# Attention score products on half the TensorE rows, two key blocks at a time

## The chip, the core and the metric

The kernel runs on one core of one Trainium2 chip. A core has TensorE (PE, with the weight loads PEld shown apart), VectorE (DVE), ScalarE (ACT), GpSimd (POOL), SyncE (SP, which here only issues DMAs), and 16 DMA engines. The metric is the device time of one execution in microseconds, as the median of several runs; lower is better.

## What is computed

`x` is 4096 x 256, `adj` 4096 x 4096 of zeros and ones; there are 8 heads with keys of 64. Every head attends over all 4096 nodes, with the entries where `adj` is zero masked away; the heads' outputs are projected, summed, added to `x` and normalised.

```python
adj = jnp.maximum(adjacency_matrix, jnp.eye(n))
keys, queries, values = (einsum('nj,hjk->hnk', x, W) for W in (Wks, Wqs, Wvs))
atts = jnp.einsum('hqk,hmk->hqm', queries, keys) / key_dim ** 0.5
atts = softmax(atts - 1e+16 * (1.0 - adj)[None], axis=-1)
y = jnp.einsum('hqm,hmk,hko->qo', atts, values, Wo)
out = layernorm(x + y)
```

## The kernel before

Two phases follow each other. `projections` makes keys, queries and values of all heads and stores them in HBM; each is held as a high part (fp32r) and a low part (bf16), so that products of two such numbers keep nearly fp32 precision. `attention` does the rest.

**Rounds.** Attention works in 64 rounds (`ROUNDS`): 4 pairs of heads times 16 groups of 256 queries (`G`, two blocks of 128). A round has 32 steps (`RS`), 16 for each head `h` of the pair. A step makes one score tile: 128 queries of one block `b` against 512 keys (`S_W`, one PSUM bank), in `ps_s`, a ring of two banks. It is one product of high parts (`scores`, L652), with `q_sb[h]` as weights and `k_sb` streamed, and two of 256 columns that add high times low and low times high (`cross`, L660). The keys of both heads lie one above the other in `k_sb` (64 partitions each) and so do the queries; `q_sb[h]` is zero in the 64 rows of the other head, which is why the product over all 128 rows gives one head's scores. GpSimd writes those zeros once, and `q_cleared` tells of it.

**What follows a score tile.** VectorE adds the mask and takes the row's extreme (`mask_tile`, L820: it reads `ps_s`, writes `row`). When a row of 8 tiles is complete, `row_extreme` (L828) gives the shift for the exponential, and ScalarE runs it over 1024 keys at a time (`exp_tile`, L748). TensorE then transposes 128 x 128 pieces of the result into `ps_t` (`turn`, L673, four to a step, a ring of four banks), ScalarE copies them out as the high part (`high_part`, L756), VectorE subtracts to get the low part (`low_part`, L834), and TensorE multiplies both by the values (`high_times_v`, L688, and `low_times_v`, L696, two products each to a step) into `ps_oy`. Once per head and round come the products with Wo (`times_wo`, L706) and ScalarE's scaling of them; GpSimd adds them to the running total and makes the masks of later rounds (L110).

**The order** is written out by hand. On every engine a list of steps is unrolled for 32 steps, and the loop runs over rounds. A piece of work of tile t stands at step t plus a fixed lag: 19 steps (`LAG`) for transposing and for both parts, 21 (`HIGH_LAG`) and 22 (`PV_LAG`) for the products with the values. TensorE's instructions of one step in a row are: the score product (L652); transpose and cross product by turns, twice; transpose and low product by turns, twice; then the two high products. `scores` of tile m waits until tile m-2 has been masked (semaphore `masked`), since it writes the same bank. VectorE does one mask tile and one low part in each step. `high_part` of tile t waits for `pv_done` of tile t-4.

**Loads.** `load_q` brings the next round's queries for one head (SP queue, three DMAs); every 16 rounds `load_k` brings the next pair's keys in eight blocks, each when the last tile that reads it has been scored.

Of the kernel before, what the change touches and what calls it, by code (L numbers as in the profile page):

```python
# [32 lines left out]
P = 128  # L33
# [13 lines left out]
class Shared:  # L47

    def __init__(self, nc, ctx, N):  # L50
# [10 lines left out]
        self.k_sb = sb("k_sb", [P, N], F32R)  # L61
# [7 lines left out]
        self.k_in = [sem(f"k_in{c}") for c in range(N // BANK)]  # L69
# [63 lines left out]
def projections(nc, sh, x, adj, wk, wq, wv, q_scr, qx_scr, k_scr, kx_scr, v_scr, vb_scr):  # L133
# [10 lines left out]
    with ExitStack() as ctx:  # L144
# [26 lines left out]
        q_cleared = sem("q_cleared")  # L171
# [13 lines left out]
        def stores(s, tiles):  # L185

            return sum(16 * (5 if t == 0 else 3) for t in range(s, tiles, RING))
# [4 lines left out]
        def _(pool):  # L192
# [5 lines left out]
            for h in range(2):  # L198
                nc.gpsimd.memset(sh.q_sb[h][:].bitcast(F32), 0.0).then_inc(q_cleared, 1)
# [12 lines left out]
        def _(sp):  # L212
# [8 lines left out]
            def store_high(t, n):  # L221

                sp.sem_inc(sp_held, 1)
                if t == 0:
                    to = sh.k_sb[:, bass.ts(n, BANK)].bitcast(F32)
                else:
                    to = (k_scr, q_scr)[t % 2][t // 2, :, bass.ts(n, BANK)]
                sp.dma_start(to, high[t % RING][:].bitcast(F32)).then_inc(stored[t % RING], 16)
# [12 lines left out]
            def chunk(r, u):  # L241
                n = 2 * r + u

                for kind, t in in_turn(TILES, CB):
                    if kind == "qk":
                        sp.wait_ge(high_done, n * TILES + (t + 1))
                        store_high(t, n)
# [21 lines left out]
            sp.wait_ge(q_cleared, 2)  # L269
# [13 lines left out]
            for c in range(CHUNKS):  # L283
                sp.sem_inc(sh.k_in[c], 16)

        @block.tensor
        def _(pe):
            pe.wait_ge(ident_done, 1)
            pe.wait_ge(q_cleared, 2)
# [132 lines left out]
def attention(nc, sh, x, adj, wo, q_scr, qx_scr, k_scr, kx_scr, v_scr, vb_scr, y_scr, out):  # L422
# [20 lines left out]
    TRING = 4  # L443
    TILES = 2 * S_UNIT
# [8 lines left out]
    with ExitStack() as ctx:  # L453
# [10 lines left out]
        low = [sb(f"low_w{s}", [P, 2, G], BF16) for s in range(TRING)]  # L464
# [30 lines left out]
        low_done = sem("low_w_done")  # L495
        pv_done = sem("pv_done")
# [20 lines left out]
        def _(sp):  # L517
# [5 lines left out]
            def load_k(i, p):  # L523

                for c in range(S_ROW):
                    sp.wait_ge(scored, TILES * i + (S_UNIT + S_ROW + c + 1))
                    sp.sem_inc(sp_held, 1)
                    sp.dma_start(k_sb[:, c * S_W:(c + 1) * S_W].bitcast(F32), k_scr[p, :, c * S_W:(c + 1) * S_W])\
                        .then_inc(k_in[c], 16)
# [5 lines left out]
            def ahead(i, p, g, new_v=False, new_k=False):  # L535
# [4 lines left out]
                for h in range(2):  # L540
# [5 lines left out]
                    if new_k and h == 1:  # L546
                        load_k(i, p)
# [90 lines left out]
        def _(pe):  # L638
            def scores(i, s):

                h, j = s // STEPS, s % STEPS
                b, c = j // S_ROW, j % S_ROW
                if j == 0:

                    pe.wait_ge(qk_in[h], 48 * i + 32 * (i // GROUPS) + (48 + 32))
                if h == 0 and b == 0:

                    pe.wait_ge(k_in[c], 16 * (i // GROUPS) + 16)
# [17 lines left out]
            def turn(i, t, k, b):  # L666
# [3 lines left out]
                if j % (STEPS // E_ROW) == 0 and k == 0 and b == 0:  # L670

                    pe.wait_ge(exp_done, EXPS * i + (h * E_UNIT + E_ROW + c + 1))
                last = nc.tensor.transpose(ps_t[t % T_RING][:, k, b * P:(b + 1) * P],  # L673
# [4 lines left out]
            def high_times_v(i, t):  # L678
# [8 lines left out]
                for k in range(2):  # L687
                    nc.tensor.matmul(ps_oy[h][:, 0, :], v_sb[h][:, 2 * j + k, :], high[t % TRING][:, k, :],  # L688
                                     start=(j == 0 and k == 0), stop=False)

            def low_times_v(i, t, k):
# [4 lines left out]
                last = nc.tensor.matmul(ps_oy[h][:, 0, :], vb_sb[h][:, 2 * j + k, :], low[t % TRING][:, k, :],  # L696
# [45 lines left out]
        def _(act):  # L742
# [67 lines left out]
        def _(dve):  # L810
# [20 lines left out]
            def low_part(i, t):  # L831

                dve.wait_ge(high_done, RS * i + (t + 1))  # L833
                nc.vector.tensor_tensor(low[t % TRING][:], ps_t[t % T_RING][:], high[t % TRING][:].bitcast(F32),  # L834
# [100 lines left out]
```

## Time and profile before

| | us |
|---|---|
| median of 3 runs | 3185.64 (3183.53 to 3185.89) |
| the profiled execution, its own time | 3183.28 |
| its span, first to last instruction | 3181.7 |
| TensorE busy | 3097.7 (97%) |
| VectorE busy | 2718.2 (85%) |
| ScalarE busy | 2523.0 (79%) |
| GpSimd busy | 966.8 (30%) |

The first 231 us are the projections, the rest is attention. Busy times are sums over the span; overlapping records of one engine count once.
### The profile page before, as it was taken

To read this page: it belongs to the slowest core of one execution; us is meant where nothing else is said; L and a number is where in the kernel's file an instruction comes from. 1 tells how busy PE (TensorE), PEld (TensorE's weight loads), DVE (VectorE), ACT (ScalarE), POOL (GpSimd) and SP (SyncE) were. 2 spreads that over 40 slices of the span, in tenths; PEclk is the share of its full clock that TensorE was granted. 3 is DMA by queue.
4 is the path that set the end of the run, shared out by engine and by line. 5 is a ranking of instruction groups with operands and counts; after the bars stand their busy time and mean duration, and the time that the engine had idled before them with its cause. 6 is when DMAs were issued, how large, how long until landed. Compare 5 with 4: busy or idle time off the path is not lost.

```text
span 3181.7 us, 80779 instructions
## 1 busy us (share of the span) xinstructions
PE 3097.7 (97%) x23488; PEld 2679.7 (84%) x23488; DVE 2718.2 (85%) x6872; ACT 2523.0 (79%) x4729; POOL 966.8 (30%) x945
## 2 busy tenths in 40 slices
PE   8869999999999999999999999999999999999998
PEld 3328888888888888888888888888888888888887
DVE  4439898989898989898989999998989888888886
ACT  5537888888888888888888888888888888888887
POOL 0013223322332233223322333233323433433432
PEclk9979999999999999999999999999999999999999
DMA  9995333223344333223335332233236323323320
GB/s 275 315 310 186 115 112 124 95 108 112 124 144 191 112 124 109 97 109 124 116 127 204 125 120 86 107 125 124 82 125 240 112 89 112 120 81 112 120 82 17
DMA packets 162526, 422.46 MB, mean 133 GB/s; under 512 B 23488, under 2 KB 106432, under 8 KB 126912
## 3 DMA queue, kind: packets, MB, share of 16 engines
q1 hardware_dynamic: 151104, 384.36, 34.1%
q0 software_dynamic: 11392, 37.76, 3.4%
q8 instruction: 11, 0.18, 0.0%
q14 instruction: 19, 0.16, 0.0%
HBM read 346.55 MB, written 71.30 MB: 131 GB/s over the span
## 4 chain that ended last, share of the span: by engine, by line
PE 78%; issue 8%; ACT 4%; DVE 2%; DVEq 1%; POOL 0%; ACTq 0%; POOLq 0%
PE ps_t L673 24%; PE ps_s L652 14%; PE ps_s L660 12%; PE ps_oy L696 12%; PE ps_oy L688 12%; PE ps_oy L706 3%; ACT high_w L756 2%; ACT row L748 1%; DVE rinv L843 1%; DVE row L820 0%; DVE ext L820 0%; DVE low_w L834 0%; ACT L756 0%; DVEq L818 0%; DVEq L833 0%
## 5 line engine op out<-in xcount | busy, mean ns | idle before, releaser
L673 PE MATMUL ps_t<-ident,row 128*128 128x128 f32 x8192 | 1890.8, 272 | 1.6 <-ACT row L748 1.6
L834 DVE TENSOR_TENSOR low_w<-ps_t,high_w 128x512 bf16<-128x512 f32 x2048 | 1412.0, 690 | 288.0 <-ACT high_w L756 263.3
L756 ACT CAST high_w<-ps_t 128x512 fp32r<-128x512 f32 x2048 | 1183.1, 586 | 511.5 <-PE ps_t L673 428.7
L820 DVE CUSTOM_DVE_ANT_0 row<-ps_s,mask 128x512 f32<-128x512 f32 x2048 | 1394.9, 681 | 38.6 <-PE ps_s L660 21.0
L748 ACT ACTIVATE row<-row,nmax 128x1024 f32<-128x1024 f32 x1024 | 1186.7, 1159 | 28.6 <-DVE nmax L828 28.6
L673 PEld LDWEIGHTS ps_t<-ident,row 128*128 128x128 f32 x8192 | 1142.7, 140 | 77.7 <-ACT row L748 1.8
L110 POOL TENSOR_SCALAR mask<-stage 128x2048 bf16<-128x2048 f32 x256 | 481.4, 1892 | 1786.1 <-DVE ext L820 1659.3
L696 PE MATMUL ps_oy<-low_w,vb_sb 128*128 128x256 bf16 x4096 | 1005.1, 273 | 0.1
L660 PE MATMUL ps_s<-kx_sb,qx_sb 128*128 128x256 bf16 x4096 | 1002.3, 272 | 0.0
L688 PE MATMUL ps_oy<-high_w,v_sb 128*128 128x256 f32 x4096 | 986.0, 322 | 0.4 <-ACT high_w L756 0.4
L652 PE MATMUL ps_s<-k_sb,q_sb 128*128 128x512 f32 x2048 | 853.5, 417 | 39.4 <-PEq L144 17.9
L688 PEld LDWEIGHTS ps_oy<-high_w,v_sb 128*128 128x128 f32 x4096 | 618.5, 191 | 24.3 <-ACT high_w L756 0.9
L660 PEld LDWEIGHTS ps_s<-kx_sb,qx_sb 128*128 128x128 bf16 x4096 | 393.2, 96 | 164.9 <-issue 3.7
L652 PEld LDWEIGHTS ps_s<-k_sb,q_sb 128*128 128x128 f32 x2048 | 385.2, 188 | 85.3 <-DVE ext L820 60.2
L696 PEld LDWEIGHTS ps_oy<-low_w,vb_sb 128*128 128x128 bf16 x4096 | 400.5, 98 | 0.6 <-DVE low_w L834 0.3
L748 ACT ACTIVATION_READ_ACCUMULATOR row<-row,nmax 128x1 f32 x1024 | 203.1, 198 | 0.0
L588 POOL TENSOR_TENSOR total<-total,y_sb 128x512 f32<-128x512 f32 x128 | 164.2, 1283 | 42.4 <-ACT y_sb L771 34.9
L820 DVE DVE_READ_ACCUMULATOR2_ANT ext<- 128x1 f32 x2048 | 170.9, 83 | 0.0
L706 PE MATMUL ps_oy<-wo_sb,o_sb 128*128 (+1 forms) x512 | 131.3, 378 | 0.7 <-ACT o_sb L761 0.7
L407 DVE SCALAR_TENSOR_TENSOR low<-ps_p,high 128x512 bf16<-128x512 f32 x64 | 44.3, 692 | 94.5 <-ACT short L372 94.5
L771 ACT ACTIVATE y_sb<-ps_oy,rinv 128x256 f32<-128x256 f32 x256 | 108.3, 479 | 1.3 <-PE ps_oy L706 1.3
L370 ACT ACTIVATE high<-ps_p 128x512 fp32r<-128x512 f32 x64 | 38.2, 597 | 86.5 <-PE ps_p L330 33.1
(46 smaller groups left out, 1013.6 us busy)
## 6 DMA issues: line engine op xcount, KB each, us to landing
stage<-in_adj_dram SPq DMA_DIRECT2D x256, 1024.0 KB, 7.0
v_scr<-v_hl SPq DMA_DIRECT2D x32, 512.0 KB, 3.6
v_sb<-v_scr SPq DMA_DIRECT2D x8, 2048.0 KB, 11.9
y_scr<-total POOLq DMA_DIRECT2D x48, 256.0 KB, 2.6
total<-y_scr POOLq DMA_DIRECT2D x48, 256.0 KB, 7.0
q_scr<-high SPq DMA_DIRECT2D x32, 256.0 KB, 2.5
vb_scr<-v_bf SPq DMA_DIRECT2D x8, 1024.0 KB, 6.7
q_sb<-q_scr SPq DMA_DIRECT2D x128, 64.0 KB, 2.3
```

Source lines behind the costliest of these rows:

```text
L110: nc.gpsimd.tensor_scalar(sh.mask[b][:, k * half:(k + 1) * half], stage_of(sh, b, k)[:], -1.0, -BIG, ALU.add, ALU.mult).then_inc(sh.half_m ...
L588: nc.gpsimd.tensor_tensor(total[:], total[:], y_sb[h][:], ALU.add).then_inc(summed, 1)
L652: nc.tensor.matmul(ps_s[s % S_RING][:], q_sb[h][:, b * P:(b + 1) * P], k_sb[:, c * S_W:(c + 1) * S_W], start=True, stop=False)
L660: last = nc.tensor.matmul(ps_s[s % S_RING][:, k * part:(k + 1) * part], qx_sb[h][:, b * P:(b + 1) * P], kx_sb[h][:, c * S_W + k * part:c * ...
L673: last = nc.tensor.transpose(ps_t[t % T_RING][:, k, b * P:(b + 1) * P], row[h][b][:, (2 * j + k) * P:(2 * j + k + 1) * P], ident[:])
L688: nc.tensor.matmul(ps_oy[h][:, 0, :], v_sb[h][:, 2 * j + k, :], high[t % TRING][:, k, :], start=(j == 0 and k == 0), stop=False)
L696: last = nc.tensor.matmul(ps_oy[h][:, 0, :], vb_sb[h][:, 2 * j + k, :], low[t % TRING][:, k, :], start=False, stop=(j == STEPS - 1 and k = ...
L706: last = nc.tensor.matmul(ps_oy[h][:, b, :], o_sb[h][:, b * P:(b + 1) * P], wo_sb[:, bass.ds(2 * (i // GROUPS) + h, 1), :].rearrange("p a ...
L748: nc.scalar.activation(tile, tile, ACT.Exp, bias=nmax[:, h, b:b + 1], scale=-1.0, accum_out=sums[:, h, b, c:c + 1]).then_inc(exp_done, 1)
L756: nc.scalar.copy(high[t % TRING][:], ps_t[t % T_RING][:]).then_inc(high_done, 1)
L820: nc.vector.tensor_tensor_reduce(row[h][b][:, c * S_W:(c + 1) * S_W], ps_s[m % S_RING][:], mask[b][:, c * S_W:(c + 1) * S_W], 1.0, 3e38, A ...
L834: nc.vector.tensor_tensor(low[t % TRING][:], ps_t[t % T_RING][:], high[t % TRING][:].bitcast(F32), ALU.subtract).then_inc(low_done, 1)
```

## The change

Two score tiles, of key blocks 2c and 2c+1, are made together. `k_sb` becomes one tile for each head: of every two key blocks one lies on partitions 0 to 63, the other on 64 to 127. `q_sb[h]` holds the head's 64 rows twice, above and below, without zeros. At each even step `scores` issues two products of 64 rows, one in each half, into the two banks of `ps_s`; it waits until all tiles before it have been masked. All four cross products follow in the even step and all four low products in the odd one, between the transposes as before. VectorE does two mask tiles and then two low parts in the even step and none in the odd one. `row_extreme` now comes behind those low parts. `high_part` waits for its own semaphore of the high products (`high_used`) and for `low_done`; `turn` waits for `low_done` of four tiles before, and `low_part` for `pv_done` of four tiles before. Queries are loaded twice (one DMA more for each head and round), keys in two DMAs for each block pair, and the zeroing of `q_sb` goes.

TensorE, last step of the loop body: before, and after the last two steps of the loop body (L656 is the score product, L664 cross, L680 transpose, L695 high and L704 low product).

```order
L652 MATMUL ps_s<-k_sb,q_sb 128x512
L673 MATMUL ps_t<-ident,row 128x128
L660 MATMUL ps_s<-kx_sb,qx_sb 128x256
L673 MATMUL ps_t<-ident,row 128x128
L660 MATMUL ps_s<-kx_sb,qx_sb 128x256
L673 MATMUL ps_t<-ident,row 128x128
L696 MATMUL ps_oy<-low_w,vb_sb 128x256
L673 MATMUL ps_t<-ident,row 128x128
L696 MATMUL ps_oy<-low_w,vb_sb 128x256
L688 MATMUL ps_oy<-high_w,v_sb 128x256 x2
```

Of the changed kernel, the same engine, the even step with the beginning of the odd one.

```order
L656 MATMUL ps_s<-k_sb,q_sb 128x512 x2
L680 MATMUL ps_t<-ident,row 128x128
L664 MATMUL ps_s<-kx_sb,qx_sb 128x256
L680 MATMUL ps_t<-ident,row 128x128
L664 MATMUL ps_s<-kx_sb,qx_sb 128x256
L680 MATMUL ps_t<-ident,row 128x128
L664 MATMUL ps_s<-kx_sb,qx_sb 128x256
L680 MATMUL ps_t<-ident,row 128x128
L664 MATMUL ps_s<-kx_sb,qx_sb 128x256
L695 MATMUL ps_oy<-high_w,v_sb 128x256 x2
L680 MATMUL ps_t<-ident,row 128x128
L704 MATMUL ps_oy<-low_w,vb_sb 128x256
```

One score product stood ahead of each step's transposes; now two stand ahead of every second step's, and the odd step begins with a transpose.

VectorE, in the first steps of the loop body before (L820 mask tile with the reading of its extreme, L834 low part).

```order
L820 ISA row,ext<-ps_s,mask 128x512
L820 ISA ext 128x1
L833 ISA
L834 TENSOR_TENSOR low_w<-ps_t,high_w 128x512
L818 REGISTER_ALU
L820 ISA row,ext<-ps_s,mask 128x512
L820 ISA ext 128x1
```

And of the changed kernel at the same place (L829 mask tile, L846 low part).

```order
L829 ISA row,ext<-ps_s,mask 128x512
L829 ISA ext 128x1
L827 REGISTER_ALU
L829 ISA row,ext<-ps_s,mask 128x512
L829 ISA ext 128x1
L842 ISA
L845 REGISTER_ALU
L846 TENSOR_TENSOR low_w<-ps_t,high_w 128x512
L842 REGISTER_ALU
L845 REGISTER_ALU
L846 TENSOR_TENSOR low_w<-ps_t,high_w 128x512
```

Mask tile and low part stood by turns; now two of the one kind stand ahead of two of the other, with a wait more for each low part.

The core of the diff:

```diff
-        self.k_sb = sb("k_sb", [P, N], F32R)
+        self.k_sb = [sb(f"k_sb{h}", [P, N // 2], F32R) for h in range(2)]
...
-    sp.dma_start(sh.q_sb[h][own, :].bitcast(F32), q_scr[p, own, cols]).then_inc(sh.qk_in[h], 16)
     for s in range(2):
+        sp.dma_start(sh.q_sb[h][s * DK:(s + 1) * DK, :].bitcast(F32), q_scr[p, own, cols]).then_inc(sh.qk_in[h], 16)
...
-                if due(TILES * i + s + 1 - S_RING):
-                    pe.wait_ge(masked, TILES * i + (s + 1 - S_RING))
-                nc.tensor.matmul(ps_s[s % S_RING][:], q_sb[h][:, b * P:(b + 1) * P], k_sb[:, c * S_W:(c + 1) * S_W],
-                                 start=True, stop=False)
+                if due(TILES * i + s):
+                    pe.wait_ge(masked, TILES * i + s)
+                for u in range(2):
+                    half = slice(u * DK, (u + 1) * DK)
+                    nc.tensor.matmul(ps_s[u][:], q_sb[h][half, b * P:(b + 1) * P],
+                                     k_sb[h][half, c * S_W:(c + 1) * S_W], start=True, stop=False)
...
-                    if scoring:
+                    if s % 2 == 0 and scoring:
                         scores(i, s)
-                    for k in range(2):
-                        lagged(turn, LAG, i, s, scoring, 0, k)
-                        if scoring:
-                            cross(i, s, k)
-                    for k in range(2):
-                        lagged(turn, LAG, i, s, scoring, 1, k)
-                        lagged(low_times_v, PV_LAG, i, s, scoring, k)
+                    for u in range(2):
+                        for k in range(2):
+                            lagged(turn, LAG, i, s, scoring, u, k)
+                            if s % 2 == 1:
+                                lagged(low_times_v, PV_LAG + 1 - u, i, s, scoring, k)
+                            elif scoring:
+                                cross(i, s + u, k)
                     lagged(high_times_v, HIGH_LAG, i, s, scoring)
...
-                    act.wait_ge(pv_done, RS * i + (t + 1 - TRING))
+                    act.wait_ge(high_used, RS * i + (t + 1 - TRING))
+                    act.wait_ge(low_done, RS * i + (t + 1 - TRING))
...
+                if due(RS * i + t + 1 - LOW_RING):
+                    dve.wait_ge(pv_done, RS * i + (t + 1 - LOW_RING))
...
-                    if scoring:
+                    if scoring and s % 2 == 0:
                         mask_tile(i, s)
-                    if s >= LAG and scoring:
-                        low_part(i, s - LAG)
-                    elif s < LAG and due(i):
-                        low_part(i - 1, s - LAG + RS)
+                        mask_tile(i, s + 1)
+                    for t in (s - 1 - LAG, s - LAG) if s % 2 == 0 else ():
+                        if t >= 0 and scoring:
+                            low_part(i, t)
+                        elif t < 0 and due(i):
+                            low_part(i - 1, t + RS)
```

## Rows read from the trace of the kernel before

**Rows 1.** The page: busy us, share of the span, and instructions of each engine.

```profile
PE 3097.7 (97%) x23488; PEld 2679.7 (84%) x23488; DVE 2718.2 (85%) x6872; ACT 2523.0 (79%) x4729; POOL 966.8 (30%) x945
```

**Rows 2.** Stretches (start:end, length), busy by engine with record counts, clock, DMA share, GB/s.

```profile
300.00:2300.00 2000.00, 1995.51 (x15908) 1789.28 (x15906) 1803.54 (x4596) 1636.31 (x3094) 639.90 (x623) 1.00 0.33 121
2500.00:3100.00 600.00, 588.05 (x4584) 519.34 (x4582) 529.44 (x1387) 505.31 (x928) 210.06 (x200) 1.00 0.29 102
```

**Rows 3.** Groups by line on VectorE, from 300 to 2300 us: busy us, mean ns, idle before.

```profile
L834 DVE TENSOR_TENSOR low_w<-ps_t,high_w 128x512 bf16<-128x512 f32 x1414 | 975.4, 690 | 184.0 <-ACT high_w L756 165.5
L820 DVE CUSTOM_DVE_ANT_0 row<-ps_s,mask 128x512 f32<-128x512 f32 x1414 | 963.6, 681 | 12.9
```

**Rows 4.** Timeline of TensorE's matmuls over one step: start us, length us, what, count.

```profile
1600.80 0.39 PE L652 MATMUL ps_s<-k_sb,q_sb 128*128 128x512 f32 x1
1601.03 0.27 PE L673 MATMUL ps_t<-ident,row 128*128 128x128 f32 x1
1601.14 0.27 PE L660 MATMUL ps_s<-kx_sb,qx_sb 128*128 128x256 bf16 x1
...
1601.36 0.27 PE L660 MATMUL ps_s<-kx_sb,qx_sb 128*128 128x256 bf16 x1
...
1601.68 0.27 PE L673 MATMUL ps_t<-ident,row 128*128 128x128 f32 x1
1601.79 0.27 PE L696 MATMUL ps_oy<-low_w,vb_sb 128*128 128x256 bf16 x1
1601.82 0.48 PE L688 MATMUL ps_oy<-high_w,v_sb 128*128 128x256 f32 x2
1602.14 0.39 PE L652 MATMUL ps_s<-k_sb,q_sb 128*128 128x512 f32 x1
```

**Rows 5.** Timeline of TensorE's weight loads over the end of that step.

```profile
1601.68 0.10 PEld L696 LDWEIGHTS ps_oy<-low_w,vb_sb 128*128 128x128 bf16 x1
1601.79 0.30 PEld L688 LDWEIGHTS ps_oy<-high_w,v_sb 128*128 128x128 f32 x2
1602.02 0.19 PEld L652 LDWEIGHTS ps_s<-k_sb,q_sb 128*128 128x128 f32 x1
1602.16 0.14 PEld L673 LDWEIGHTS ps_t<-ident,row 128*128 128x128 f32 x1
```

**Rows 6.** Timeline of TensorE around the products with Wo.

```profile
1000.07 0.27 PE L696 MATMUL ps_oy<-low_w,vb_sb 128*128 128x256 bf16 x1
...
1000.42 1.02 PE L706 MATMUL ps_oy<-wo_sb,o_sb 128*128 x4
...
1001.52 0.27 PE L673 MATMUL ps_t<-ident,row 128*128 128x128 f32 x1
```

**Rows 7.** Timeline of VectorE.

```profile
1602.15 0.15 DVE L828 TENSOR_REDUCE nmax<-ext 128x1 f32<-128x8 f32 x1
1602.22 0.68 DVE L820 CUSTOM_DVE_ANT_0 row<-ps_s,mask 128x512 f32<-128x512 f32 x1
...
1602.83 0.69 DVE L834 TENSOR_TENSOR low_w<-ps_t,high_w 128x512 bf16<-128x512 f32 x1
1603.43 0.68 DVE L820 CUSTOM_DVE_ANT_0 row<-ps_s,mask 128x512 f32<-128x512 f32 x1
```

**Rows 8.** Timeline of ScalarE.

```profile
1601.99 0.59 ACT L756 CAST high_w<-ps_t 128x512 fp32r<-128x512 f32 x1 [0.48 <-PE ps_t L673]
1602.47 1.15 ACT L748 ACTIVATE row<-row,nmax 128x1024 f32<-128x1024 f32 x1
...
1603.62 0.57 ACT L756 CAST high_w<-ps_t 128x512 fp32r<-128x512 f32 x1
```

**Rows 9.** Waits from 300 to 2300 us: us in total, times, longest.

```profile
PEld ps_s L652 <- DVE ext L820: 22.4, 89, 0.3
```

**Rows 10.** The page, DMA issues: count, KB each, us from issue to landing.

```profile
q_sb<-q_scr SPq DMA_DIRECT2D x128, 64.0 KB, 2.3
```

More of the change, by code:

```diff
@@ L68, in __init__ @@
         self.qk_in = [sem(f"qk_in{h}") for h in range(2)]
-        self.k_in = [sem(f"k_in{c}") for c in range(N // BANK)]
+        self.k_in = [[sem(f"k_in{h}{c}") for c in range(N // BANK // 2)] for h in range(2)]
         self.adj_in = [[sem(f"adj_in{b}{k}") for k in range(HALVES)] for b in range(QB)]
@@ L185, in stores @@
         def stores(s, tiles):
-            return sum(16 * (5 if t == 0 else 3) for t in range(s, tiles, RING))
+            return sum(16 * (6 if t == 0 else 3) for t in range(s, tiles, RING))
         block = ctx.enter_context(nc.Block())
@@ L219, in _, with store_high @@
             adj_rows = adj.rearrange("(g b p) n -> g b p n", b=QB, p=P)
-            def store_high(t, n):
+            def store_high(t, r, u):
                 sp.sem_inc(sp_held, 1)
                 if t == 0:
-                    to = sh.k_sb[:, bass.ts(n, BANK)].bitcast(F32)
-                else:
-                    to = (k_scr, q_scr)[t % 2][t // 2, :, bass.ts(n, BANK)]
-                sp.dma_start(to, high[t % RING][:].bitcast(F32)).then_inc(stored[t % RING], 16)
+                    for hh in range(2):
+                        sp.dma_start(sh.k_sb[hh][u * DK:(u + 1) * DK, bass.ts(r, BANK)].bitcast(F32),
+                                     high[0][hh * DK:(hh + 1) * DK, :].bitcast(F32)).then_inc(stored[0], 16)
+                else:
+                    sp.dma_start((k_scr, q_scr)[t % 2][t // 2, :, bass.ts(2 * r + u, BANK)],
+                                 high[t % RING][:].bitcast(F32)).then_inc(stored[t % RING], 16)
             def store_cross(t, part, n, src):
@@ L282, in _ @@
                 sp.sem_inc(sh.qk_in[h], 32)
-            for c in range(CHUNKS):
-                sp.sem_inc(sh.k_in[c], 16)
+            for h in range(2):
+                for c in range(CHUNKS // 2):
+                    sp.sem_inc(sh.k_in[h][c], 32)
         @block.tensor
@@ L443, in attention @@
     TRING = 4
+    LOW_RING = 4
     TILES = 2 * S_UNIT
@@ L463, in attention @@
         high = [sb(f"high_w{s}", [P, 2, G], F32R) for s in range(TRING)]
-        low = [sb(f"low_w{s}", [P, 2, G], BF16) for s in range(TRING)]
+        low = [sb(f"low_w{s}", [P, 2, G], BF16) for s in range(LOW_RING)]
         wo_sb = sb("wo_sb", [P, H, O])
@@ L495, in attention @@
         low_done = sem("low_w_done")
+        high_used = sem("high_used")
         pv_done = sem("pv_done")
@@ L544, in ahead @@
                         load_v(p, h)
-                    if new_k and h == 1:
-                        load_k(i, p)
+                    if new_k:
+                        load_k(i, p, h)
                     sp.wait_ge(scored, TILES * i + (h + 1) * S_UNIT)
@@ L672, in turn @@
                     pe.wait_ge(exp_done, EXPS * i + (h * E_UNIT + E_ROW + c + 1))
+                if k == 0 and b == 0 and due(RS * i + t + 1 - T_RING):
+                    pe.wait_ge(low_done, RS * i + (t + 1 - T_RING))
                 last = nc.tensor.transpose(ps_t[t % T_RING][:, k, b * P:(b + 1) * P],
@@ L687, in high_times_v @@
                 for k in range(2):
-                    nc.tensor.matmul(ps_oy[h][:, 0, :], v_sb[h][:, 2 * j + k, :], high[t % TRING][:, k, :],
-                                     start=(j == 0 and k == 0), stop=False)
+                    last = nc.tensor.matmul(ps_oy[h][:, 0, :], v_sb[h][:, 2 * j + k, :], high[t % TRING][:, k, :],
+                                            start=(j == 0 and k == 0), stop=False)
+                last.then_inc(high_used, 1)
             def low_times_v(i, t, k):
@@ L695, in low_times_v @@
                     pe.wait_ge(low_done, RS * i + (t + 1))
-                last = nc.tensor.matmul(ps_oy[h][:, 0, :], vb_sb[h][:, 2 * j + k, :], low[t % TRING][:, k, :],
+                last = nc.tensor.matmul(ps_oy[h][:, 0, :], vb_sb[h][:, 2 * j + k, :], low[t % LOW_RING][:, k, :],
                                         start=False, stop=(j == STEPS - 1 and k == 1))
@@ L833, in low_part @@
                 dve.wait_ge(high_done, RS * i + (t + 1))
-                nc.vector.tensor_tensor(low[t % TRING][:], ps_t[t % T_RING][:], high[t % TRING][:].bitcast(F32),
+                if due(RS * i + t + 1 - LOW_RING):
+                    dve.wait_ge(pv_done, RS * i + (t + 1 - LOW_RING))
+                nc.vector.tensor_tensor(low[t % LOW_RING][:], ps_t[t % T_RING][:], high[t % TRING][:].bitcast(F32),
                                         ALU.subtract).then_inc(low_done, 1)
```

27 lines of the change are left out of this document (12 added, 15 removed).

## The prediction, made before the changed kernel was run

> **What bounds the kernel now.** I read the busy shares of the page first, then the stretches, then the order of single instructions, since a busy share says who is full and only the order says what a matmul costs. TensorE is busy 97% of the span, VectorE 85%, ScalarE 79% [rows 1]. In the stretch from 300 to 2300 us TensorE is busy 1995.5 of 2000 us at full clock, the 2.4 GHz level, VectorE 1803.5 (90%), ScalarE 1636.3 (82%), and the DMA engines a third [rows 2]. So TensorE is the bound, and there is a second engine close behind it. In this stretch VectorE masks 1414 tiles, one for each step [rows 3]: 2000 / 1414 = 1.414 us a step, 45.3 us a round of 32 steps.
>
> TensorE's order within a step shows where that goes. From the score product's start to the next one's is 1602.14 - 1600.80 = 1.34 us. The product of 512 columns takes .23 us until the transpose behind it starts; a transpose takes .11 until the cross product behind it, though it streams only 128 columns; from the last low product to the next score product is .35, which is .11 for the low product and .12 for each of the two high ones [rows 4]. Beside this runs the chain of weight loads: one load in each slot, .11 apart, and .23 for the two of the high products, so about .115 each [rows 5]. Every matmul here has a load of its own, and the loads run one after the other, one slot ahead of their matmuls. That is the second thing to see: a transpose can't be done in less than .11 because the next load takes that long. TensorE has two chains, streaming and loading, and the score product is the place where streaming (.23) is longer than loading (.11).
>
> The Wo products add, twice a round, 1001.52 - 1000.07 = 1.45 us where a step without them takes .35 + .23 = .58, so .87 each [rows 4, 6]. 32 x 1.34 + 2 x .87 = 44.6; the rest up to 45.3 is short waits, of which waiting for a masked bank is 22.4 us over 2000, .5 us a round [rows 9].
>
> **What the change takes from TensorE.** Per pair of steps the score products and the slots around them cost 2 x (.12 for the last high product + .23) = .70 us before. After, there is one last high product ahead of the pair of score products (.12), the pair itself, and in the odd step a last high product directly ahead of a transpose (.12). What the pair costs isn't in the trace: no record of before uses fewer than 128 rows. Its bounds from both sides:
>
> - Both products start together: .23, what one costs today. Sum .12 + .23 + .12 = .47, a gain of .23 for each pair.
> - They share the streaming but their two loads follow one another, as all loads do now: the second product starts one load, .11, after the first, and the transpose behind waits for its end. .34, sum .58, a gain of .12.
> - They run one after the other: .46, sum .70, nothing gained.
> - Going from 128 rows to 64 and back empties the array first: a cost on top, below.
>
> I take the second, since the rows show loads .11 apart without exception and nothing that lets two go at once [rows 5]. The other twenty matmuls of the pair keep their number and columns: eight transposes, four cross, four low and four high products. They only change places, in slots of .11 whichever of them is the neighbour. 64 rounds x 16 pairs = 1024 pairs x .12 = 123 us. Against the profiled execution's 3183.3 us this gives 3060; the median of the runs stands 2.4 above that execution, so 3062.
>
> The page "TensorE: Matmul & The Clock Gate" of the Trainium skill (Part 2, on LDWEIGHTS) says that a load's time goes with its columns and not with its rows. By that a load of 64 rows is not shorter, which is what the second case assumes. No row of before shows a load of 64 rows.
>
> **What hides the rest.** VectorE's work is unchanged in amount: from mask to low part .61, from low part to mask .60 [rows 7], 32 x 1.21 = 38.7 us a round, and four reductions for the extremes and four small ones for the sums, of .07 (start to next start) to .15 each, so 39.3 to 39.9. The stretch gives 1803.5 / 2000 x 45.3 = 40.8 as an upper bound, records' overlaps and tails included [rows 2]. TensorE after would need 45.3 - 16 x .12 = 43.3, so VectorE still has 2.5 us or more a round. ScalarE needs 1636.3 / 2000 x 45.3 = 37.0 [rows 2], and has 6.
>
> The pairing sets a new wait: both products wait for all earlier tiles to be masked, where before the bank of two tiles ago was enough; behind it on TensorE stands everything. I follow one pair from the first score product at 0: the first transpose at .34, the last cross product of the first tile .33 later at .67, its record .27 long and the handover .04 (ScalarE starts at 1601.99 after a transpose from 1601.68 of .27) [rows 4, 8], so the first tile can be masked from .98, the second from 1.59 (a mask tile's .61) to 2.27, and with .04 the next pair may start from 2.31. TensorE comes there at 2 x 1.34 - .12 = 2.56. So .25 are left. VectorE's two low parts lie behind the masks and take 1.20, up to 3.40, or .84 in the next pair, ahead of .98. The small reductions, .07 to .15 for one and up to .45 where three meet, use up most of the .25 a few times a round; the waiting of .5 us a round [rows 9] should stay about that. If this cover went, each .1 us of lateness in each pair would cost 102 us.
>
> ScalarE's high part and VectorE's low part get waits more, but for things a full pair of steps older: `high_part` of tile t waits for tile t-4, whose high products stand two steps before the transposes of t. An exponential (1.15 from start to the next high part) lies between two high parts [rows 8]: the high part of an odd tile is due when its transposes end, at about 1.1 us of the pair, and its low part at 2.8, so a delay of one exponential is hidden. The low products of the odd step read tiles whose low parts ended at .84 of this pair, and come at 1.3 or later. `row_extreme` moves behind two low parts, .6 us later than now; its exponential starts at the next step's place in the order, behind a high part that isn't due before 1.1, so nothing waits.
>
> **Loads and the first phase.** One query load of 64 KB more for each head and round, 2.3 us to land [rows 10], with half a round ahead of its use. Keys are loaded earlier than now, in the same bytes. In the projections one more DMA for each of 8 key blocks, on a queue of some hundred: I count 0 to 5 us for it, and nothing in the sum. The last 16 rounds, with the normalisation, have TensorE busy 588 of 600 us [rows 2]; 2% of them, some 14 us, are waits of the other engines and stay.
>
> **Rivals.**
>
> Both start together. Then TensorE needs 45.3 - 16 x .23 = 41.6 us a round, against VectorE's 39.3 to 40.8, so VectorE is at 94 to 98% and the masks come in time with .2 us to spare or less; I add .4 to .8 us a round of waits, so 42.0 to 42.4, a gain of 2.9 to 3.3 x 64 = 186 to 211 us: 2973 to 3000, say 2990. For it speaks that the two halves share no rows and no bank. Against it: nothing in the trace loads two sets of weights at once. The page "TensorE: Matmul & The Clock Gate" (Part 3) of the Trainium skill states for products packed into separate row groups that they start about 4 ns apart. By that page this rival would be the outcome; here no run shows it yet.
>
> Slower: TensorE empties at each change between 128 and 64 rows, twice a pair, 2048 times in all. The two high products' records end at 1601.82 + .48 = 1602.30; the second one's slot began .12 before 1602.14, at 1602.02, so it is .28 long where its slot is .12 [rows 4]: .16 is what a matmul is still on its way when the next could begin. If each change waits for that, it costs 2 x .16 = .32 a pair against a gain of .23 at best: .09 x 1024 = 92 us slower, 3278. If the load too can only begin then, another .19 (the score product's load record [rows 5]) is open each time: .70 against .23, 481 us slower, about 3667. The point from which this decides is .115 us for a change. If a change costs only about .055, this rival with both starting together gives the forecast's time from another cause. The page "TensorEngine Tiling (Array Packing)" of the Trainium skill (Key Properties) says that changing the tiling mode, not just the tile, drains TensorE. No row of before holds such a change; by this rule, with the array's drain taken from the rows, the time would be the 3278 of this rival.
>
> The change doesn't do what it says: the two products run one after the other, .70 a pair as before, and the added waits and loads cost between nothing and a few us: 3185, within 10 either way. The trace can't exclude it.
>
> A late VectorE holds the pair back: the two mask tiles end after TensorE's arrival. By the working above .25 us are spare; only if two mask tiles in a row cost much more than 2 x .61, which the trace shows by turns only, does it decide. .1 us more each would leave .05, and give back perhaps 20 us.
>
> **How the numbers follow.** Forecast (shared streaming, one load or an equal bubble lost, 3010 to 3110): .35. Together (2960 to 3010): .26. Partly lost to changes or late masks (3110 to 3179): .07. No change, one after the other (3179 to 3192): .05. Slower by emptied arrays: .27, half of it below 3290. Faster by over 0.2%, which is about what a measurement of this kernel can tell: .67; same .05; slower .28. A range from 2965 to 3290 leaves out .14 above and some .03 below.
>
> **What would show it.** The score product's two records start .11 apart (forecast), under .02 apart (together), .23 apart (no change); from the second to the transpose .23, and from the last high product to the first score product .12. More than that at either edge is the change of rows, .28 or more where the array empties. Per round 43.3 us, and a pair of steps 2.56. Waits for masked tiles should stay near .5 us a round, VectorE's busy share in the middle stretch rise to 94%, ScalarE's to 86%. A gap ahead of mask tiles instead of ahead of low parts, or TensorE idle for VectorE several us a round, would say that the cover was wrong.

## The result, and the profile after

| | before | after |
|---|---|---|
| median, us | 3185.1 | 3269.1 (3267.5 to 3269.8) |
| ratio, 95% interval | | 1.0264 (1.0246 to 1.0281) |
| span of the profiled execution | 3181.7 | 3267.1 |

The change makes the kernel 84 us slower. The page and the stretches of the changed kernel, in the columns of [rows 1, 2]:

```profile
PE 3169.9 (97%) x23488; PEld 2548.6 (78%) x23488; DVE 2728.1 (84%) x6872; ACT 2526.3 (77%) x4729; POOL 966.2 (30%) x943
300.00:2300.00 2000.00, 2000.00 (x15509) 1656.59 (x15508) 1763.16 (x4482) 1598.47 (x3018) 618.43 (x602) 1.00 0.34 120
```

TensorE is still the bound, at full clock, while the loads' busy share falls from 84 to 78% and VectorE, which should have risen to 94% of this stretch, stands at 88%. Nobody got busier; TensorE got longer for the same count of matmuls.

Where, its timeline shows (start us, length us, what), at the edge of an odd and an even step, to hold against [rows 4]:

```profile
1602.40 0.27 PE L704 MATMUL ps_oy<-low_w,vb_sb 128*128 128x256 bf16 x1
1602.43 0.48 PE L695 MATMUL ps_oy<-high_w,v_sb 128*128 128x256 f32 x2
1602.84 0.50 PE L656 MATMUL ps_s<-k_sb,q_sb 64*128 64x512 f32 x2
1603.26 0.33 PE L680 MATMUL ps_t<-ident,row 128*128 128x128 f32 x1
1603.43 0.27 PE L664 MATMUL ps_s<-kx_sb,qx_sb 128*128 128x256 bf16 x1
1603.54 0.27 PE L680 MATMUL ps_t<-ident,row 128*128 128x128 f32 x1
```

And its weight loads there, to hold against [rows 5]:

```profile
1602.40 0.30 PEld L695 LDWEIGHTS ps_oy<-high_w,v_sb 128*128 128x128 f32 x2
1602.83 0.19 PEld L656 LDWEIGHTS ps_s<-k_sb,q_sb 64*128 64x128 f32 x2
1603.26 0.14 PEld L680 LDWEIGHTS ps_t<-ident,row 128*128 128x128 f32 x1 [0.24 <-issue]
1603.27 0.15 PEld L664 LDWEIGHTS ps_s<-kx_sb,qx_sb 128*128 128x128 bf16 x1
```

Two things are to be seen. First, the two score products run side by side, loads included: both loads together take .19 us and both products .50, no more than one (the starts are 3 ns apart in the records). Second, nothing is loaded ahead across the edge. Before, the score product's load began when the last high product began; here it begins at 1602.83, .21 us after the last high product's slot began (1602.84 - .21 = 1602.63), where the slot is .12. Then the next 128-row load begins only at 1603.26, with .24 us idle on the load side and nobody to blame ("issue"), so from the pair to the transpose are .42 where one product takes .23; and from the transpose to the cross product are .17 where it is .11. The change of rows costs .09 + .19 + .055 = .34 us a pair, running side by side saves .235: a loss of .10, 1024 times.

The .19 has two parts. The score product's record is .50 long where it was .39 [rows 4]: at an edge a record begins with its matmul's load (1602.83 and 1602.84), not, as the description of the records above has it, when the matmul begins to stream. So .10 of the .19 is the pair's own load, which nothing hides now, and .09 is a wait like the one ahead of the pair. The two edges are then alike: a wait of .09, and behind it an open load that costs .10 for the pair and .055 for the transpose. Both waits end at the same point, .07 us before the end of the last matmul's record (the ends, modelled, are at 1602.905 for the high product and 1603.332 for the pair): that holds at every edge from 300 to 2300 us to within .01.

By the starts of the score products the whole difference of 85.4 us in span splits up: attention begins 6.2 us later (236.9 against 230.8), the very first round takes 48.3 instead of 34.6 (13.6), the other 63 rounds give 64 (46.43 against 45.27 us in the middle), and 1.6 come at the end. So 20 of the 85 are not in the steady rounds. In a middle round the edges cost 16 x .105 = 1.7, of which .5 come back, since before .5 us a round were lost to masked banks [rows 9] and now nothing is: the second mask tile of a pair ends .11 us or more, mostly .13 to .21, ahead of the next pair's loads.

### The profile page after: what moved, and what is told of

Same layout as the page of the kernel before. It is cut to its first block, busy times and chain, and to the rows that moved or that the text cites. A ratio compares the mean times of both kernels' runs of the same rounds, so it can differ in the third digit from the quotient of the medians.

```text
span 3267.1 us, 83671 instructions
## 1 busy us (share of the span) xinstructions
PE 3169.9 (97%) x23488; PEld 2548.6 (78%) x23488; DVE 2728.1 (84%) x6872; ACT 2526.3 (77%) x4729; POOL 966.2 (30%) x943
## 4 chain that ended last, share of the span: by engine, by line
PE 89%; issue 2%; ACT 1%; DVE 1%; DVEq 0%; POOL 0%; ACTq 0%; POOLq 0%
PE ps_t L680 31%; PE ps_oy L695 14%; PE ps_s L664 14%; PE ps_s L656 13%; PE ps_oy L704 13%; PE ps_oy L714 3%; ACT L785 1%; DVE row L829 0%; ACT row L756 0%; ACT std L785 0%; ACT high_w L765 0%; DVE ext L829 0%; POOL total L601 0%; ACTq L814 0%; DVEq L905 0%
## 5 line engine op out<-in xcount | busy, mean ns | idle before, releaser
L680 PE MATMUL ps_t<-ident,row 128*128 128x128 f32 x8192 | 1952.1, 279 | 2.5 <-ACT row L756 1.9
L829 DVE CUSTOM_DVE_ANT_0 row<-ps_s,mask 128x512 f32<-128x512 f32 x2048 | 1334.1, 689 | 380.3 <-PE ps_s L664 362.4
L680 PEld LDWEIGHTS ps_t<-ident,row 128*128 128x128 f32 x8192 | 1147.2, 140 | 320.5 <-DVE low_w L846 207.7
L846 DVE TENSOR_TENSOR low_w<-ps_t,high_w 128x512 bf16<-128x512 f32 x2048 | 1315.0, 683 | 7.5 <-ACT high_w L765 7.1
L695 PE MATMUL ps_oy<-high_w,v_sb 128*128 128x256 f32 x4096 | 981.2, 321 | 0.1
L664 PE MATMUL ps_s<-kx_sb,qx_sb 128*128 128x256 bf16 x4096 | 952.2, 274 | 0.0
L704 PE MATMUL ps_oy<-low_w,vb_sb 128*128 128x256 bf16 x4096 | 947.6, 272 | 0.0
L695 PEld LDWEIGHTS ps_oy<-high_w,v_sb 128*128 128x128 f32 x4096 | 618.7, 191 | 23.7 <-ACT high_w L765 0.7
L656 PE MATMUL ps_s<-k_sb,q_sb 64*128 64x512 f32 x2048 | 512.9, 498 | 47.7 <-DVE ext L829 29.5
L664 PEld LDWEIGHTS ps_s<-kx_sb,qx_sb 128*128 128x128 bf16 x4096 | 457.5, 112 | 5.6 <-issue 4.4
L704 PEld LDWEIGHTS ps_oy<-low_w,vb_sb 128*128 128x128 bf16 x4096 | 397.2, 97 | 0.5 <-DVE low_w L846 0.3
L656 PEld LDWEIGHTS ps_s<-k_sb,q_sb 64*128 64x128 f32 x2048 | 192.0, 184 | 213.9 <-issue 70.1
L829 DVE DVE_READ_ACCUMULATOR2_ANT ext<- 128x1 f32 x2048 | 170.7, 83 | 0.0
```

The source lines that it names most:

```text
L656: nc.tensor.matmul(ps_s[u][:], q_sb[h][half, b * P:(b + 1) * P], k_sb[h][half, c * S_W:(c + 1) * S_W], start=True, stop=False)
L664: last = nc.tensor.matmul(ps_s[s % S_RING][:, k * part:(k + 1) * part], qx_sb[h][:, b * P:(b + 1) * P], kx_sb[h][:, c * S_W + k * part:c * ...
L695: last = nc.tensor.matmul(ps_oy[h][:, 0, :], v_sb[h][:, 2 * j + k, :], high[t % TRING][:, k, :], start=(j == 0 and k == 0), stop=False)
L829: nc.vector.tensor_tensor_reduce(row[h][b][:, c * S_W:(c + 1) * S_W], ps_s[m % S_RING][:], mask[b][:, c * S_W:(c + 1) * S_W], 1.0, 3e38, A ...
L846: nc.vector.tensor_tensor(low[t % LOW_RING][:], ps_t[t % T_RING][:], high[t % TRING][:].bitcast(F32), ALU.subtract).then_inc(low_done, 1)
```

## Experiments

The eleven runs are told in the order of the question. Ratios are to the kernel before on the same chip.

### Is it the pairing or the change of rows?

**pairs_128**

```diff
-                    nc.tensor.matmul(ps_s[u][:], q_sb[h][half, b * P:(b + 1) * P],
-                                     k_sb[h][half, c * S_W:(c + 1) * S_W], start=True, stop=False)
+                    nc.tensor.matmul(ps_s[u][:], q_sb[h][u][:, b * P:(b + 1) * P],
+                                     k_sb[h][:, c * S_W:(c + 1) * S_W], start=True, stop=False)
```

> The changed kernel with its order, its waits and its key layout, but each score product over all 128 rows: q_sb exists twice for each head, with zeros in the other half, as weights for the lower or the upper key block. The change of rows is gone, and so is the running side by side. Theory A (changing between 128 and 64 rows costs .34 us a pair, .09 ahead of the products, .19 behind them up to the transpose, .055 from that to the cross product): the pair costs .12 + 2 x .23 + .12 = .70 us again, so about 3185, or down to 3155 if the waits for masked banks of the kernel before (.5 us a round) go with the pairing. Rival B (the pairing itself is what costs, by the later masks, the wait for both banks or the new wait for low parts ahead of the transposes): stays at 3265 or rises above it, since .23 us of streaming comes on top.

Measured: 3220.1, ratio 1.011 (1.009 to 1.013). With the gain from running side by side gone too, it is 49 us faster than the changed kernel, so the 64 rows are a net loss by themselves. But it is 35 above the kernel before, not 0 to 30 below: pairing costs something too. VectorE's timeline shows one half of it:

```profile
1604.24 0.69 DVE L834 CUSTOM_DVE_ANT_0 row<-ps_s,mask 128x512 f32<-128x512 f32 x1 [0.21 <-PE ps_s L669]
1604.86 0.08 DVE L834 DVE_READ_ACCUMULATOR2_ANT ext<- 128x1 f32 x1
1604.86 0.69 DVE L834 CUSTOM_DVE_ANT_0 row<-ps_s,mask 128x512 f32<-128x512 f32 x1
1605.47 0.08 DVE L834 DVE_READ_ACCUMULATOR2_ANT ext<- 128x1 f32 x1
1605.47 1.28 DVE L851 TENSOR_TENSOR low_w<-ps_t,high_w 128x512 bf16<-128x512 f32 x2
```

And the weight loads of TensorE after it:

```profile
1605.32 0.30 PEld L700 LDWEIGHTS ps_oy<-high_w,v_sb 128*128 128x128 f32 x2
1605.61 0.30 PEld L661 LDWEIGHTS ps_s<-k_sb,q_sb 128*128 128x128 f32 x2
```

The second mask tile ends at 1604.86 + .69 = 1605.55, and the pair's first load starts .06 later, at 1605.61. It could have started at 1605.55, with the last high product. The load begins .06 after the mask's end in 87% of the pairs from 300 to 2300 us, so the loop over VectorE is the bound there by some .05 us. A middle round takes 45.58, .3 more than before; the rest is the first round (50.3) and the later begin.

**single_64**

```diff
+                own = slice(h * DK, (h + 1) * DK)
-                nc.tensor.matmul(ps_s[s % S_RING][:], q_sb[h][:, b * P:(b + 1) * P], k_sb[:, c * S_W:(c + 1) * S_W],
+                nc.tensor.matmul(ps_s[s % S_RING][:], q_sb[h][own, b * P:(b + 1) * P], k_sb[own, c * S_W:(c + 1) * S_W],
```

> The kernel before, in its old order, with one edit: the score product reads only the 64 rows of its own head, of weights and of keys, and leaves out the zeros. The result is the same. TensorE changes rows 2 x 2048 times, twice as often as in the changed kernel, and nothing runs side by side. Theory A: .34 us more for each step, 2048 x .34 = 696, so about 3880. Rival B (pairing costs, the change of rows does not): 3185.

Measured: 3827.6, ratio 1.202 (1.200 to 1.204), 643 us more, for reading half the rows and computing the same. That is .314 a step (.326 in a middle round, 55.70 against 45.27). TensorE, as above:

```profile
1602.55 0.48 PE L689 MATMUL ps_oy<-high_w,v_sb 128*128 128x256 f32 x2
1602.96 0.50 PE L653 MATMUL ps_s<-k_sb,q_sb 64*128 64x512 f32 x1
1603.38 0.33 PE L674 MATMUL ps_t<-ident,row 128*128 128x128 f32 x1
1603.55 0.27 PE L661 MATMUL ps_s<-kx_sb,qx_sb 128*128 128x256 bf16 x1
```

The same .42 and .17, with a single product and no pair in the program. It makes hardly a difference whether the product is on the lower half (first head, .428 from it to the transpose) or the upper (second, .423).

**single_64_h0**

```diff
+                own = slice(h * DK, (h + 1) * DK) if h == 0 else slice(0, P)
```

> The kernel before, with score products of 64 rows for the first head of each pair of heads only (half the steps), the second head's over all 128 rows. Theory A (a fixed price for each change of rows): half of what all 2048 products cost, 643 / 2 = 321 us on top of 3185, 3506. If part of the price of that run came from something that all steps share (a bound that moved to another engine), it isn't half: under 3450 or over 3560.

Measured: 3496.8, ratio 1.098 (1.096 to 1.099), 312 us more, .305 for each of the 1024 products, and .326 for each in a middle round (50.49 us), as in single_64. The price goes with the number of changes.

### Is running side by side worth what it should be?

**same_half** (both products on the lower half)

```diff
-                    half = slice(u * DK, (u + 1) * DK)
+                    half = slice(0, DK)
```

> The changed kernel, but both products of a pair use the lower 64 rows, so the second computes with the first one's keys and its scores are not the reference's. The changes of rows are as many as in the changed kernel; only the running side by side is gone. Theory A: the second starts .23 us after the first, 1024 x .23 = 236 on top of 3269, about 3505. Rival C (the two products side by side slow each other, so that the pairing gains little): under 3400.

Measured: 3509.8, ratio 1.102 (1.100 to 1.104), 241 above the changed kernel, .235 a pair. The two products are now .73 us together instead of .50, and the transpose comes .66 after the first instead of .42:

```profile
1601.69 0.73 PE L656 MATMUL ps_s<-k_sb,q_sb 64*128 64x512 f32 x2
1602.35 0.33 PE L680 MATMUL ps_t<-ident,row 128*128 128x128 f32 x1
```

```profile
1601.69 0.29 PEld L656 LDWEIGHTS ps_s<-k_sb,q_sb 64*128 64x128 f32 x2
```

This run also takes the price apart. The two loads follow one another again (.29 for both instead of .19), and the second is made ahead. From the first product's start to the second's are .34: .23 of streaming and .11 of the first load, which nothing hid. From the second's start to the transpose are .32: .23 of streaming and .09 of waiting.

**one_product**

```diff
-                for u in range(2):
+                for u in range(1):
```

> The changed kernel without the second product of a pair; the odd tile's scores are made of its cross products alone, so the scores are not the reference's. Theory A (the second product is free, loads included; the price is all in the change of rows): within 5 us of the changed kernel, 3264 to 3274, and the .42 us from the product to the transpose stays. Rival C (two at once slow each other): faster by up to .19 x 1024 = 195, about 3075.

Measured: 3267.0, ratio 1.026 (1.024 to 1.028). The second product is free to within 2 us of 3269, and a middle round is 46.43 us in both. The whole of its streaming and of its load is hidden; the slowing is all in the edges.

### What do the edges cost, and what do they depend on?

**turn_last**

```diff
+                            if end:
+                                lagged(high_times_v, HIGH_LAG, i, s, scoring)
+                                lagged(low_times_v, PV_LAG + 1 - u, i, s, scoring, k)
                             lagged(turn, LAG, i, s, scoring, u, k)
-                            if s % 2 == 1:
+                            if s % 2 == 1 and not end:
```

> The changed kernel with the odd step's last instructions in another order on TensorE: low product, low product, high products, low product, and a transpose last, directly ahead of the two score products of 64 rows. In the changed kernel a high product of 256 columns stands there. Theory A1 (the array is emptied ahead of the products: they start some .09 us after the streaming of the last matmul has ended, and a transpose streams half as many columns): the way in gets shorter by .05 to .06 us, 1024 x .055 = 56, so about 3213. Theory A2 (the .21 us between the last high product and the pair is a fixed time from the start of whatever instruction stands ahead): the transpose's slot takes .21 as the high product's does and the high product's gets .12, so it stays at 3269. Rival B (masked banks come late): stays at 3269 or above.

Measured: 3291.7, ratio 1.034 (1.032 to 1.035), 23 slower instead of 56 faster.

```profile
1600.65 0.28 PE L704 MATMUL ps_oy<-low_w,vb_sb 128*128 128x256 bf16 x1
1600.77 0.27 PE L680 MATMUL ps_t<-ident,row 128*128 128x128 f32 x1
1600.98 0.50 PE L656 MATMUL ps_s<-k_sb,q_sb 64*128 64x512 f32 x2
```

```profile
1600.97 0.19 PEld L656 LDWEIGHTS ps_s<-k_sb,q_sb 64*128 64x128 f32 x2 [0.17 <-DVE ext L834]
```

From the transpose to the pair are .20 to .21 us, as from a high product. Ending on an instruction with half the columns gains nothing at the way in. But the case doesn't decide for theory A2, a fixed time from the start: the transpose takes a slot of .11 like a product of 256 columns, and its record is as long (.27), so it isn't shorter in time, and the load again begins .07 before its record's end (1601.04). An array that has to finish its last matmul fits as well. The slower time is in the slots: the low product takes .12 instead of .11, the last transpose .094 more than before, and the second high product only .087 less; with .005 more from the pair to the transpose behind it this is .023 a pair, 23 us.

**cross_first**

```diff
                             lagged(turn, LAG, i, s, scoring, u, k)
-                            elif scoring:
-                                cross(i, s + u, k)
```

with the two lines put ahead of the transpose instead.

> The changed kernel with cross product and transpose swapped in the even step, so that a cross product, whose load is bf16, comes directly behind the two score products, and every tile is complete one slot (.11 us) earlier. Theory A: TensorE doesn't wait for masks in the steady rounds, so an earlier tile brings nothing; what the way out costs (.19 to the next instruction and .055 behind it) may change with the kind of load: between nothing and .055 x 1024 = 56 less, 3213 to 3269. Rival B (pairing costs by late masks): .11 us less a pair, about 3155.

Measured: 3232.3, ratio 1.015 (1.013 to 1.016), 37 faster than the changed kernel.

```profile
1605.42 0.48 PE L695 MATMUL ps_oy<-high_w,v_sb 128*128 128x256 f32 x2
1605.83 0.50 PE L656 MATMUL ps_s<-k_sb,q_sb 64*128 64x512 f32 x2
1606.27 0.28 PE L664 MATMUL ps_s<-kx_sb,qx_sb 128*128 128x256 bf16 x1
1606.39 0.27 PE L680 MATMUL ps_t<-ident,row 128*128 128x128 f32 x1
```

With a cross product behind the pair the .055 beyond the .42 are nearly gone: .43 to the cross product and .12 on to the transpose, .55 in all against .59. What stands behind the edge matters a little, and the bulk stays. The change of rows then costs .09 + (.55 - .34) = .30 a pair, where .34 is .23 + .11 of a score product and a transpose without an edge. That is still more than the .235 it gains.

### What did pairing cost, and is there a better version?

**pairs_128_cf** (pairs_128 with the edit of cross_first)

> The pairs over all 128 rows (3220), with cross product and transpose swapped in the even step, so that each tile is complete one slot (.11 us) earlier. In that run each pair's first load begins .06 us after the end of the second mask tile and .05 later than it could. Theory D (there the loop from score product over cross product and two mask tiles back to the next score product is the bound, by some .05 us a pair): the wait goes, 1024 x .05 = 51 less, about 3169, which is below the kernel before, whose own mask waits are gone too. If the .05 are something else (a price of two score products in a row on TensorE), it stays at 3220.

Measured: 3196.0, ratio 1.0036 (1.0022 to 1.0051): 24 us less than pairs_128, half of what was expected. A middle round falls from 45.58 to 45.17, just under the 45.27 of before. The load now starts with the last high product in all but two pairs of a round, which still wait .10 each. The .05 a pair would be .8 us a round or 51 in all; .41 x 64 = 26 came. Of the waits .68 a round went, and .25 came back as longer slots: behind a score product over 128 rows the first slot is .12 when a cross product stands there and .11 when a transpose does, and the score product's own is .235 instead of .23.

**before_cf** (the kernel before with the same exchange)

> The kernel before with cross product and transpose swapped in each step, so that a tile is complete .11 us earlier. Theory D: the kernel before loses .67 us a round to waits (45.27 measured, 44.6 of work), most of it for a masked bank; an earlier tile gives back part of it, up to 64 x .67 = 43, so 3142 to 3185.

Measured: 3211.7, ratio 1.009 (1.007 to 1.010), 27 slower, where 0 to 43 faster was expected; a middle round is 45.73. The waits for a masked bank from 300 to 2300 us fall from 22.4 us [rows 9] only to 16.2, and the longer slots cost more than that. The waits of the weight loads show where they come from:

```profile
PEld ps_s L660 <- issue: 223.7, 1335, 0.3
PEld ps_s L652 <- DVE ext L820: 16.2, 88, 0.2
```

Behind a score product the transpose's load is made ahead [rows 5], the cross product's is not: it begins when the score product's slot has ended. The reason is not shown.

**after_alone0** and **pairs_128_cf_alone0** (the first 18 steps of the first round unpaired)

```diff
+                    if isinstance(i, int) and i == 0 and s < 18:
+                        scores(i, s, alone=True)
+                        for k in range(2):
+                            cross(i, s, k)
+                        continue
```

> The changed kernel, but in the first 18 steps of the very first round, in which TensorE has no transposes yet, each score product is issued alone at its own step and waits only for the tile two before, as in the kernel before. Theory: the first round of the changed kernel took 48.3 us against 34.6 before, since with both banks filled and emptied together TensorE and VectorE take turns there (TensorE waits 1.1 to 1.2 us for masks in each pair) and the clock stays at 1.2 GHz for longer. With this edit some 13 of those us go, 3255. If the long first round has another cause, it stays at 3269.

> The pairs over all 128 rows with the cross product first (3196), with the same edit of the first 18 steps. Its steady round is 45.17 us against 45.27 of the kernel before; 14.8 us of its time are the longer first round. Expected: 3196 - 14 = 3182, a little below the kernel before or level with it; the 5.7 us by which attention begins later than before stay.

Measured: 3265.1, ratio 1.0250 (1.0236 to 1.0264), and 3184.0, ratio 0.9996 (0.9987 to 1.0005). Over 128 rows the first round falls from 49.4 to 37.7 us, 12 of the 14 expected, and the version is level with the kernel before. Over 64 rows it falls only from 48.3 to 44.5, 4 of the 13 expected. The opening stretch of before, of the changed kernel, and of these two in the order of their names tells why (columns as in [rows 2]; the clock is the last but two):

```profile
231.00:300.00 69.00, 66.48 (x465) 52.69 (x466) 59.59 (x159) 48.47 (x89) 11.58 (x12) 0.94 0.64 224
```

```profile
231.00:300.00 69.00, 52.09 (x304) 35.82 (x304) 40.41 (x112) 31.17 (x58) 14.47 (x16) 0.70 0.65 225
```

```profile
231.00:300.00 69.00, 62.13 (x337) 39.42 (x338) 45.24 (x122) 34.89 (x64) 14.44 (x16) 0.74 0.63 223
```

```profile
231.00:300.00 69.00, 60.47 (x401) 45.16 (x402) 52.36 (x141) 41.51 (x76) 14.48 (x16) 0.88 0.64 227
```

The mean granted clock of these 69 us is 0.94 before and 0.70 after: in the changed kernel TensorE waits 1.1 to 1.2 us for masks in every pair and runs at the 1.2 GHz level until 272 us, in the kernel before until 239. Unpaired over 64 rows the waits are gone, but each step has its own two changes of rows, it matmuls at 1.26 us a step, and the level changes only at 267 us:

```profile
238.96 0.79 PE L659 MATMUL ps_s<-k_sb,q_sb 64*128 64x512 f32 x1
239.69 0.61 PE L667 MATMUL ps_s<-kx_sb,qx_sb 128*128 128x256 bf16 x2
240.22 0.79 PE L659 MATMUL ps_s<-k_sb,q_sb 64*128 64x512 f32 x1
```

The later begin of attention wasn't undone alone, so its cause isn't shown. It is 4.5 to 6 us in every version with the new key layout, but kernels with the old one differ by up to 3 us too (230.8 to 233.7). The DMA queue's rows fit: to put the first pair's keys into `k_sb`, SyncE takes 11.4 us in all to issue eight DMAs before and 21.7 to issue sixteen after.

## Why the prediction was wrong, point by point

**The bound.** Right: TensorE before and after, at full clock in the middle.

**The price of a pair.** This is the step that failed: the term of .34 for the two score products, a gain of .12 a pair, which came out as a loss of .10. I wrote that the two loads follow one another, .11 apart, "since the rows show loads .11 apart without exception", and took a pair at .34 with no price for changing rows, a gain of .12. Both halves of it were wrong, with opposite signs. The loads of the two halves start 3 ns apart and the second product is free (one_product: 2 us), so the gain was .235 and not .12. This agrees with the page "TensorE: Matmul & The Clock Gate" of the Trainium skill (Part 3), which gives some 4 ns between products in separate row groups. And each pair pays .34 for the two changes of rows (single_64: .31 to .33 in a kernel without pairs), which I had put at nothing. All loads of before were of one kind, over the same 128 rows; that they stood .11 apart said nothing on loads in other rows.

**The rival that came true** is the slower one: its 3278 stood against 3269. It named the place and the turning point (.115 a change, measured .17 and a loss) rightly. That its number came so close is luck, in three ways. It had a second form in which a load can't be made ahead across a change either; that is what the records show, and that form was priced at 3667, not at 3278. The wait at a change is .09 and not .16, and the open load behind it costs .10 and .055 and not .19 each time: .09 + .10 + .09 + .055 = .34, against 2 x .16 = .32 of the first form and .70 of the second. And of the 84 us 20 come from the later begin and the first round, which its sum didn't hold, while the steady rounds gave 64 and not 92. That the array is emptied is the rule of the page "TensorEngine Tiling (Array Packing)" of the Trainium skill (Key Properties), and the records agree with it so far as they show: no load crosses an edge, and each begins .07 before the modelled end of the last matmul. What the array does in the .24 us in which the load side is idle, no record shows.

**Late masks.** I left .25 us of cover, on a handover of .04 from TensorE to VectorE, read from ScalarE's row. A mask tile begins .20 after the cross product's end when VectorE is idle. (In the code an increment of a semaphore stands between the wait and the mask tile; that this is the .16 wasn't tried.) So over 128 rows the cover was .05 short, as pairs_128 shows, and in the changed kernel the edges themselves hid it: its pairs are longer, and mask waits fell from .5 us a round to none. The way back, from a mask tile's end to the next load, took .06 and not the .04 of my working.

**The first phase and the first round.** I had 0 to 5 us for the stores; attention begins 6.2 later. The first round's 13.6 I hadn't looked at: the cover worked out for a full pair doesn't exist where TensorE has no transposes to do between.

**ScalarE, the lags, the new waits** for low parts and high products: no cost found. The profile does name `DVE low_w L846` as the releaser of 145.6 us of waits ahead of the transposes' loads, but they are all at the edge, and with the same wait and no change of rows (pairs_128) they are gone. The row, from 300 to 2300 us:

```profile
PEld ps_t L680 <- DVE low_w L846: 145.6, 603, 0.2
```

## What to carry to other kernels

Ask of a matmul on fewer rows what stands before and behind it: here two changes between 128 and 64 rows cost .34 us, more than a product of 512 columns takes (.23), so the 64-row form pays only if a stretch between two changes saves more than that. Two products side by side don't; how a longer stretch does wasn't tried, since it wants more PSUM banks than are free. And test the cheapest half alone first: reading 64 rows instead of 128 in the old kernel was an edit of two lines and showed the whole price.

## What was unexpected of the hardware

- Reading half the rows for one product in each step made the kernel 20% slower, at equal work and full clock in the middle.
- Two loads of weights for separate halves start together (.19 us for both), where loads over all rows, or of the same half (same_half), stand .11 apart. One load of 64 rows takes .18 us, one of 128 rows .19.
- At every change between 128 and 64 rows, in both directions, the next load begins .07 us before the modelled end of the last matmul, be it a product of 512 or 256 columns or a transpose of 128. No load is made ahead across the change.
